# Turning quantised MLP weights on VectorE instead of TensorE in a fused transformer layer

## The diff under test

The codes are loaded so that each 32 x 32 block of a weight lies where its transpose is wanted (four transfers per chunk, one for each 32 partitions). VectorE transposes all 32 x 32 blocks of a chunk in one instruction (`flip`), ScalarE copies the high part from SBUF and GpSimd, not VectorE, subtracts for the low part. The scales are loaded in the new order and those of gate and up are moved once by 16 small TensorE products (`scale_turn`). Two unpacking steps take a tensor of shift amounts in place of a constant. The hidden channels of the normalised rows are permuted to match (`norm2`). At the start, the products that sum the weights' squares stand ahead of the key rope products, and one latent product comes later. The step lists are new.

```diff
             for i in range(4):
+                r = slice(32 * i, 32 * i + 32)
+                for m, s in enumerate((gate_s, up_s)):
+                    sp.dma_start(SG[r, m, :].rearrange("p (t b) -> p t b", b=8),
+                                 s[512 * i:512 * i + 512, :].rearrange("(t a) b -> a t b", a=32))\
+                        .then_inc(ld_s, 16)
...
             def load_codes(q):
-                if m < 2:
-                    sp.dma_start(CODES[a].rearrange("p (n w) -> p n w", n=4),
-                                 (gw, uw)[m][:, 4 * c:4 * c + 4, :]).then_inc(ld_raw[a], 16)
+                for i in range(4):
+                    r = RAW[32 * i:32 * i + 32, a, :]
+                    if m < 2:
+                        w = (gate_w, up_w)[m][512 * c:512 * c + 512, 32 * i:32 * i + 32]
+                        sp.dma_start(r.rearrange("p (t w) -> p t w", w=32),
+                                     w.rearrange("(t b) w -> b t w", b=32)).then_inc(ld_raw[a], 16)
...
             # GpSimd
+            def flip_low(q):
+                pool.wait_ge(s_whl, q + 1)
+                nc.gpsimd.tensor_tensor(flipped(q, 1), TURNED[q // 8], flipped(q, 0), ALU.subtract)\
+                    .then_inc(s_wll, 1)
             # ScalarE
-            def whi(j):
-                act.wait_ge(s_wax, j + 1)
-                    nc.scalar.activation((WG, WU)[m][0][:, k, 512 * c:512 * c + 512], src,
-                                         ACT.Copy).then_inc(s_whl, 1)
+            def flip_high(q):
+                act.wait_ge(s_flip, q + 1)
+                nc.scalar.activation(flipped(q, 0), TURNED[q // 8], ACT.Copy).then_inc(s_whl, 1)
             # TensorE, start
             latent(0, 0)
-            columns(1)
             pe.wait_ge(s_sq, 3)
             nc.tensor.matmul(bank(7, 3), ones[:, :], NF[:, 0:3], start=True, stop=True)\
                 .then_inc(s_nsum, 1)
+            columns(1)
             latent(1, 0)
             pe.wait_ge(s_kr2, 4)
             pe.wait_ge(s_xt2, 2)
-            key_rope(0)
             pe.wait_ge(s_sq, 6)
             for i, c in ((3, 4), (4, 4), (5, 5)):
                 mm = nc.tensor.matmul(PS[:, 7, c:c + 1], ones[:, :], NF[:, i:i + 1],
                                       start=i != 4, stop=i != 3)
             mm.then_inc(s_nsum, 1)
+            key_rope(0)
             key_rope(1)
-            latent(0, 1)
...
-            def wjob(j):
-                for a in range(4):
-                    if m < 2:
-                        src = DQ[:, q % 2, 256 * a + 128 * k:256 * a + 128 * k + 128]
-                    mm = nc.tensor.transpose(PS[:, aux_bank("weights", j), 128 * a:128 * a + 128],
-                                             src, ident[:, :])
-                mm.then_inc(s_wax, 1)
+            def scale_turn():
+                for c in range(4):
+                    for i in range(4):
+                        mm = nc.tensor.matmul(o[32 * i:32 * i + 32, c, :, :],
+                                              ident[:, 32 * c:32 * c + 32],
+                                              s[:, :, :, 2 * i:2 * i + 2], start=True, stop=True,
+                                              tile_position=(0, 32 * i), skip_group_check=True)
+                mm.then_inc(s_gp, 1)
...
             pe.wait_ge(s_ex, 2 * NQ)
-            pe.wait_ge(s_wfr, len(WJOBS))
+            pe.wait_ge(s_wll, len(CHUNKS))
             # VectorE
-                    link(V_.tensor_scalar(t, y, 0x00070007, 9, ALU.bitwise_and,
-                                          ALU.logical_shift_left))
+                    link(V_.scalar_tensor_tensor(out=t, in0=y, scalar=0x00070007, in1=by(0),
+                                                 op0=ALU.bitwise_and, op1=ALU.logical_shift_left))
-                    link(V_.tensor_scalar(y, y, 0x00080008, 12, ALU.bitwise_and,
-                                          ALU.logical_shift_left))
+                    link(V_.scalar_tensor_tensor(out=y, in0=y, scalar=0x00080008, in1=by(1),
+                                                 op0=ALU.bitwise_and, op1=ALU.logical_shift_left))
-            def wlo(j):
-                    V_.tensor_tensor(w[1][:, k, cols], src, w[0][:, k, cols], ALU.subtract)\
-                        .then_inc(s_wfr, 1)
+            def flip(q):
+                dve.wait_ge(s_deq, q + 1)
+                if q:
+                    dve.wait_ge(s_wll, q)
+                V_.transpose(out=DQ[:, 1, :], in_=DQ[:, 0, :]).then_inc(s_flip, 1)
```

More of the change, by code:

```diff
@@ L66, in layer_kernel @@
         BITS = sb("BITS", [128, 512], I32)
+        SHIFT = sb("SHIFT", [128, 2], I32)
         DQ = sb("DQ", [128, 2, 1024])
@@ L195, in layer_kernel @@
         s_nl = sem("s_nl")
-        s_wax = sem("s_wax")
+        s_gp = sem("s_gp")
+        s_gx = sem("s_gx")
+        s_flip = sem("s_flip")
         s_whl = sem("s_whl")
-        s_wfr = sem("s_wfr")
+        s_wll = sem("s_wll")
         s_rot = sem("s_rot")
@@ L284, in layer_kernel @@
         LOAD_STEP = 10
[L285 to L289, removed]
[7 rows of a table removed]
[L297 to L304, removed]
+        JOB_STEPS = [0, 0, 0, 0, 0, 0, 0, 0, 0, 0, 0, 0, 11, 12, 15, 19, 20, 22, 23, 26, 27, 30, 31,
+            35, 59, 59, 59, 63, 67, 67, 68, 71, 73, 74, 75, 76, 103, 105, 107, 111, 114, 115, 116,
+            119, 119, 120, 122, 127]
+        QHI_STEPS = [0, 0, 0, 0, 21, 27, 31, 39, 67, 71, 78, 79, 115, 119, 124, 127]
+        UNIT_STEPS = [0, 0, 0, 0, 0, 0, 0, 0, 0, 0, 0, 0, 0, 0, 1, 2, 2, 3, 3, 3, 3, 3, 3, 4, 5, 5,
[7 rows of a table added]
+        SHIFT_STEPS = [0, 13, 45, 61, 90, 110, 139, 157]
+        VALUE_STEPS = [0, 0]
+        SPLIT_STEPS = [3, 3, 4, 5, 5, 8]
+        SCALE_STEPS = [14, 19, 20, 36]
+        SPREAD_STEPS = [38, 51, 88, 90, 130, 135, 143, 148, 152, 162, 166, 170]
+        DEQUANT_STEPS = [42, 56, 93, 107, 132, 143, 147, 151, 159, 163, 171, 173]
+        FLIP_STEPS = [47, 64, 104, 111, 143, 148, 152, 159, 164, 167, 174, 178]
         assert len(JOB_STEPS) == 6 * GROUPS and len(UNIT_STEPS) == len(UNITS)
@@ L310, in layer_kernel @@
         CHUNKS = [(m, c) for m in range(2) for c in range(4)] + [(2, c) for c in range(4)]
-        WJOBS = [(m, c, k) for m, c in CHUNKS for k in range(2)]
         EARLY = [("R", 2), ("S", 2), ("N", 2)]
@@ L340, in layer_kernel @@
             AUX += [("unit", u) for u in at(UNIT_STEPS, t, UNITS_UPTO[0])]
-            AUX += [("weights", j) for j in at(WJOB_STEPS, t)]
             AUX += [("shift", n) for n in at(SHIFT_STEPS, t, 1)]
@@ L344, in layer_kernel @@
                 AUX += [("scale", 0)]
+            if t == SCALE_STEPS[3]:
+                AUX += [("turn", 0)]
         AUX_BANK = [5 + (i + 1) % 3 if i < TURNS else 7 for i in range(len(AUX))]
@@ L393, in value_bank, with flipped @@
             return 1 + v if v < 2 else aux_bank("values", v)
+        TURNED = [DQ[:, 1, :].rearrange("p (t k b) -> p t k b", t=16, k=2),
+                  DQ[:, 1, :].rearrange("p (j t b) -> p j t b", j=2, t=16)]
+        def flipped(q, part):
+            m, c = CHUNKS[q]
+            if m < 2:
+                w = (WG, WU)[m][part].rearrange("p k (t i b) -> p t k i b", t=NT, i=4)
+                return w[:, :, :, c, :]
+            return WD[part][:, :, 64 * c:64 * c + 64].rearrange("p t (j b) -> p j t b", j=2)
         PARTS = [slice(0, 2), slice(2, PR)]
@@ L433, in _ @@
             sp.dma_start(WO[:, :, :], w_o.rearrange("(k p) e -> p k e", p=128)).then_inc(ld_wo, 16)
[L434 to L442, removed]
+            for i in range(4):
[4 more added lines that the diff above has]
+                        .then_inc(ld_s, 16)
+                sp.dma_start(SG[r, 2, :].rearrange("p (j t) -> p j t", j=8),
+                             down_s[:, 16 * i:16 * i + 16].rearrange("(j b) t -> b j t", b=32))\
+                    .then_inc(ld_s, 16)
             def load_codes(q):
@@ L449, in load_codes @@
                     sp.wait_ge(s_deq, q - 1)
-                if m < 2:
-                    sp.dma_start(CODES[a].rearrange("p (n w) -> p n w", n=4),
-                                 (gw, uw)[m][:, 4 * c:4 * c + 4, :]).then_inc(ld_raw[a], 16)
-                else:
-                    sp.dma_start(CODES[a], dw[:, c // 2, 512 * (c % 2):512 * (c % 2 + 1)])\
-                        .then_inc(ld_raw[a], 16)
+                for i in range(4):
+                    r = RAW[32 * i:32 * i + 32, a, :]
+                    if m < 2:
+                        w = (gate_w, up_w)[m][512 * c:512 * c + 512, 32 * i:32 * i + 32]
+                        sp.dma_start(r.rearrange("p (t w) -> p t w", w=32),
+                                     w.rearrange("(t b) w -> b t w", b=32)).then_inc(ld_raw[a], 16)
+                    else:
+                        w = down_w[64 * c:64 * c + 64, 256 * i:256 * i + 256]
+                        sp.dma_start(r.rearrange("p (j w) -> p j w", w=256),
+                                     w.rearrange("(j b) w -> b j w", b=32)).then_inc(ld_raw[a], 16)
```

(119 more changed lines are left out.)

2 lines of the change are left out of this document (removed), and 14 rows, old and new, of the table UNIT_STEPS.

## The program it belongs to

```python
# x: (1, 1024, 256) fp32; 16 heads, latent width 128, 64 nope + 64 rope channels, 16 value channels
def attn(x):
    c_kv, x_dq = x @ W_dkv, x @ W_dq
    k_rope = rope(x @ W_kr)
    q_nope = einsum('bsk,hkc->bhsc', x_dq, W_qc)
    q_rope = rope(einsum('bsk,hkr->bhsr', x_dq, W_qr))
    k_nope = einsum('bsk,hkc->bhsc', c_kv, W_uk)
    v      = einsum('bsk,hkd->bhsd', c_kv, W_uv)
    score  = causal(q_nope @ k_nope^T + q_rope @ k_rope^T)
    return merge_heads(softmax(score / 4) @ v) @ W_o

def ffn(x):       # weights are 4-bit codes, two per int32, with one scale per block of 32
    Wg, Wu = dequant(gate_w, gate_s), dequant(up_w, up_s)     # 2048 x 256
    Wd     = dequant(down_w, down_s)                          # 256 x 2048
    return (gelu(x @ Wg.T) * (x @ Wu.T)) @ Wd.T

x = x + layernorm(attn(layernorm(x)))
x = x + layernorm(ffn(layernorm(x)))
```

## The kernel as it stood

| what | before |
|---|---|
| time, median of 3 | 443.72 us |
| profiled execution, time / span | 443.2 / 441.3 us |
| TensorE matmul busy | 406.7 us (92%) |
| TensorE weight load busy | 210.1 us (48%) |
| VectorE busy | 301.4 us (68%) |
| ScalarE busy | 227.5 us (52%) |
| GpSimd busy | 175.2 us (40%) |
| mean granted TensorE clock | 0.988 |
| chain that ended last, by engine | TensorE 67%, VectorE 23%, ScalarE 4%, issue 3% |

### Its profile

One profiled execution on the slowest core, in us unless ns is written; L12 is line 12 of the kernel. 1 busy time (PEld: TensorE's weight loads), 2 busy tenths in 40 slices (PEclk: granted clock), 3 DMA queues, 4 the chain that ended last, 5 costly groups with the idle time before them and its releaser, 6 DMA issues.

```text
span 441.3 us, 7482 instructions
## 1 busy us (share of the span) xinstructions
PE 406.7 (92%) x2691; PEld 210.1 (48%) x2691; DVE 301.4 (68%) x591; ACT 227.5 (52%) x350; POOL 175.2 (40%) x212
## 2 busy tenths in 40 slices
PE   2887799999999999999999979999999999999992
PEld 1334344334354334454344545554666666556661
DVE  5397799538993279863499978565677765676654
ACT  3554564664357744558545356555434455544451
POOL 3342353245332555245444452452433433244433
PEclk9998999999999999999999989999999999999998
DMA  9945563446012562026620010000000000000001
GB/s 216 234 88 139 123 163 66 107 96 144 26 25 48 138 150 48 1 58 175 150 73 26 25 49 24 2 0 1 2 0 2 0 2 0 1 12 25 12 1 48
DMA packets 37251, 27.61 MB, mean 63 GB/s; under 512 B 16224, under 2 KB 31328, under 8 KB 37216
## 3 DMA queue, kind: packets, MB, share of 16 engines
q1 hardware_dynamic: 32256, 25.57, 24.2%
q10 hardware_dynamic: 4960, 1.57, 1.8%
HBM read 8.26 MB, written 1.05 MB: 21 GB/s over the span
## 4 chain that ended last, share of the span: by engine, by line
PE 67%; DVE 23%; ACT 4%; issue 3%; POOL 1%; DMA 1%; DVEq 0%; ACTq 0%
PE PS L1002 13%; PE PS L1006 12%; PE PS L1004 12%; DVE MXB L1543 9%; PE PS L1357 9%; PE PS L1221 5%; PE PS L1152 4%; PE PS L1186 2%; PE PS L1103 2%; DVE RAW L1612 2%; DVE BITS L1616 1%; ACT PT L873 1%; PE PS L1268 1%; DVE RAW L1621 1%; PE PS L1158 1%
## 5 line engine op out<-in xcount | busy, mean ns | idle before, releaser
L873 ACT ACTIVATE PT<-PS,nrm 128x1024 f32<-128x1024 f32 (+3 forms) x96 | 86.0, 899 | 71.6 <-PE PS L1006 71.3
L1543 DVE TENSOR_REDUCE MXB<-PS 128x1 f32<-128x512 f32 (+3 forms) x152 | 91.2, 655 | 16.5 <-PE PS L1158 13.3
L722 POOL TENSOR_TENSOR QQ<-PT,QQ 128x512 f16<-128x512 f32 x32 | 37.1, 1158 | 84.8 <-ACT QQ L982 84.8
L1002 PE MATMUL PS<-QQ,KK 128*128 128x512 f16 (+3 forms) x192 | 62.7, 329 | 0.0
L1006 PE MATMUL PS<-QQ,KK 128*128 128x512 f16 (+3 forms) x192 | 62.2, 326 | 0.0
L1004 PE MATMUL PS<-QQ,KK 128*128 128x512 f16 (+3 forms) x192 | 62.2, 326 | 0.0
L1152 PE MATMUL PS<-KK,QQ 128*128 128x512 f16 (+3 forms) x192 | 50.9, 330 | 9.1 <-issue 3.0
L676 POOL TENSOR_SCALAR_AFFINE_SELECT PT<-PT 128x256 f32<-128x256 f32 x64 | 28.4, 446 | 68.9 <-ACT PT L873 68.5
L968 ACT ACTIVATE PT<-PS,SM 128x512 f32<-128x512 f32 x32 | 22.0, 687 | 58.7 <-PE PS L1006 58.7
L1357 PE MATMUL PS<-WP,QQ 128*128 128x256 f16 x384 | 47.2, 273 | 0.7 <-ACT QQ L982 0.5
L1357 PEld LDWEIGHTS PS<-WP,QQ 128*128 128x128 f16 x384 | 37.4, 98 | 11.9 <-ACT QQ L982 0.8
(11 more groups left out here) (199 smaller groups left out, 765.2 us busy)
## 6 DMA issues: line engine op xcount, KB each, us to landing
KK<-KST SPq DMA_DIRECT2D x28, 128.0 KB, 2.4
STG<-STG SPq DMA_DIRECT2D x48, 64.0 KB, 2.0
QQ<-QN SPq DMA_DIRECT2D x24, 128.0 KB, 2.3
QQ<-WP SPq DMA_DIRECT2D x24, 128.0 KB, 2.3
KK<-KR SPq DMA_DIRECT2D x8, 256.0 KB, 4.2
QQ<-QN SPq DMA_DIRECT2D x16, 64.0 KB, 2.0
QQ<-WP SPq DMA_DIRECT2D x16, 64.0 KB, 2.0
RAW<-L_ffn_gate_W_packed_dram SPq DMA_DIRECT2D x4, 256.0 KB, 3.3
```

The costliest lines, as they stand in the source:

```text
L722: nc.gpsimd.tensor_tensor(IH[:, k % 3, 1, :], itr[:, k % 2, :], IH[:, k % 3, 0, :], ALU.subtract).then_inc(m_lo, 1)
L873: nc.scalar.activation(PT[:, k % 2, 2 * p:2 * p + 2, 0:w], PS[:, 2 * p:2 * p + 2, 0:w], ACT.Exp, scale=ESC).then_inc(s_ex, 1)
L1002: nc.tensor.matmul(out_, lhs[0], rhs[0], start=start, stop=False, skip_group_check=not check)
L1543: V_.tensor_reduce(MXB[:, n % 2, part, s, h0:h0 + nh], bank(aux_bank("unit", u), nh * (k1 - k0)).rearrange("p (h t) -> p h t", h=nh), AX.X ...
```

## Measured

Run time went up by 2.6%.

The changed kernel took 455.46 us (median, 454.58 to 457.1), beside 444.08 us for the kernel before on the same chip: a ratio of 1.0261, with a 95% interval of 1.0224 to 1.0298. It is 11.6 us slower. The profiled execution has a span of 455.4 us. (The attention loop has 192 steps; the 180 given above was a slip.)

A forecast was written before the change was run, and what follows sets the result against it. TensorE was taken as the bound from 75 to 310 us, except near 230 to 262. Sum: 443.7 - 16.4 (TensorE relief) + 5 (relief lost there) - 1.2 (start) = 431.1, so 431 us, range 424 to 439.

The forecast's parts named there:

- TensorE is the bound from 75 to 310 us: Weight preparation beside attention: TensorE, busy 225.6 of 235 us, sets the pace, except from 230 to 262 us.
- a relief of 16 us: TensorE in the attention: 96 turns removed (0.214 us each, 20.5 us), scale products added (4.1 us), net about 16 us.
- Unpacking adds at most 9.5 us to VectorE.: Two unpacking steps per chunk on VectorE: two-tensor form at 815 ns against 420 ns, at most 9.5 us more.
- GpSimd gains twelve subtractions, but has slack.: GpSimd during weight preparation: twelve added subtractions fit into its slack; no time was charged for them.
- The transposes: VectorE: twelve block transposes, at most 1.38 us each, 16.6 us in all, replace 24 subtractions of 690 ns, also 16.6.
- The scale turn: TensorE: 16 small fp32 products turning the scales, each showing as two, 32 times 0.128, or 4.1 us added.
- The start: Kernel start: weight sums no longer stand behind the first key rope products, 1.94 us on the chain; 1.2 us gain counted.
- The way to the other side: Whole attention stage: VectorE becomes the bound through a serial chain per chunk, about 5 us of waits, 448 us; slower 0.07.

## Looking back

### Why the prediction was wrong

It forecast 431 us, 13 us faster; the change made the kernel 11.6 us slower (444.08 to 455.46 us). The main cause: VectorE, which sets the pace of the last third of the attention, got 22.4 us more unpacking time (30.5 to 52.9 us), and most of that is standing still for GpSimd. TensorE's weight loads waited 23.9 us for VectorE's row maxima from 75 to 310 us, where they had waited 9.7. When the two unpacking steps got their constant-shift form back, 5.8 us returned (449.21 us). When GpSimd's new subtraction was replaced by a memset, with VectorE's program untouched, 8.2 us returned (446.20 us). With both, 10.1 us returned and the kernel took 443.26 us, a ratio of 1.0033 to the kernel before. (The us returned are counted beside the kernel before of the same set, 442.8 us, where the changed kernel stands at 454.4.)

**"TensorE is the bound from 75 to 310 us", and a relief of 16 us.** This step failed first, in the bound and in the size. In the kernel before, with the four fp32 turns of each weight job replaced by one light product (the MLP weights are then ones), 5 to 6 us of TensorE went and the time fell by 1.9 us (ratio 0.9956, 0.9933 to 0.9979). About a third came back, so TensorE was the bound only in part. The reading behind the step was the busy time of 225.6 in 235 us. Matmul spans overlap and their ends are modelled, so such a share says how closely matmuls follow each other, not how little room is left. The weight loads were busy for only 107.0 of the 235 us, and the list of waits had them held 23.2 us by the softmax exponentials and 9.7 by VectorE's maxima in that stretch (23.7 and 10.6 with the light product). The Trainium skill, "Perfetto Trace Analysis", section "Identifying the Most-Contended Engine", calls the matmul share a poor measure and points, among others, to the share of weight loads instead; this case agrees, 96% against 46%.

The size: a turn was priced at 0.214 us, from eight turns that began at 257.87 us. Around them the granted clock was 0.54 (last column but two), most of it at the lower of its two levels, after TensorE had stood 2.4 us for VectorE:

```profile
256.50:260.00 3.50, 3.36 (x23) 2.82 (x23) 2.80 (x6) 1.74 (x4) 1.68 (x1) 0.54 0.23 75
```

At full clock (1.00 from 127 to 133 us) four turns hold TensorE for 0.43 us until the next product begins, 0.11 each:

```profile
129.84 0.60 PE L1103 MATMUL PS<-ident,DQ 128*128 128x128 f32 x4
130.27 0.27 PE L1002 MATMUL PS<-QQ,KK 128*128 128x256 f16 x1
```

From the first turn of a job to the next other product the 96 turns held TensorE for 13.1 us, not the 20.5 that the sum takes.

**"Unpacking adds at most 9.5 us to VectorE."** The mis-sized term. The form costs what was allowed for: a step takes 0.69 us when nothing else runs, 0.27 more than its 0.42 before, 6.5 us for 24 steps. Nearly all of the other 15.9 of the 22.4 us is waiting: eleven of the 24 steps began while a GpSimd scaling or subtraction ran, ended about 0.55 us after it and took 1.4 to 2.5 us, 16.4 us above 0.69 in all, where the kernel before had few such cases. The bound was taken from a mean of 815 ns, and that mean already held such cases: ten of those twelve instructions took 0.68 us, one 0.96 and one 2.02. The two-tensor form put alone into the kernel before cost 5.0 us (448.32 us), with steps of 0.73 and 0.87 us, because there GpSimd had less to do.

**"GpSimd gains twelve subtractions, but has slack."** It has, but its idle share was the wrong thing to look at. The subtractions are 27.8 us (2.1 to 2.6 each), and a transpose frees the buffer for the next scaling, so that scaling and subtraction run as one block of 4.7 us just as VectorE turns to unpacking. GpSimd's causal selections stand behind that block too: TensorE's weight loads waited 5.6 us for them, 1.1 before, and from 263.8 to 270.2 us the chain that ended last runs through scaling, subtraction and selections. A memset in place of the subtractions, which took 0.95 us and reads nothing from SBUF, brought back 8.2 us. The Trainium skill, "SBUF — State Buffer", section "Who interferes with whom", has two-input VectorE instructions contend with GpSimd instructions that read SBUF, not with those that only write it. The trace agrees: in that run three changed steps began during a memset and took 0.69 us, as alone, and the mean of the second changed step fell from 1.39 to 0.93 us. How the 8.2 us divide between VectorE's steps and the selections that now come sooner, no run shows.

**The transposes.** Here the prediction was right: 1.234 us each, 14.8 us in all, where 1.38 and 16.6 were allowed, in place of subtractions of 0.69 us. As a trade between these two VectorE gains 1.5 us.

**The scale turn.** It was put at 4.1 us of TensorE; the 32 products that the trace shows for the 16 count 0.7 us of busy time.

**The start.** The sums did come earlier and VectorE was ready for the first group 1.4 us sooner (a memset ahead of the loop at 46.3 instead of 47.7 us). But TensorE then stood 1.9 us before the first scores and went on at a mean granted clock of 0.71 from 50 to 54 us, partly at the lower of its two levels, and the first exponential began at 56.4 instead of 52.5 us. The gain of 1.2 us didn't come. Nor is the start a large part of the loss: by step 16 the lag was 0.2 us (77.39 against 77.18), and with the constant shift and the memset the exponentials of step 136 came 0.6 us before those of the kernel before (230.72 against 231.36), from the same start. No run tested the start by itself.

**The clock.** The prediction left it out. TensorE, which stood longer, was granted 0.80 of full clock from 250 to 275 us, where the kernel before had 0.93. What this cost, no run separates. It isn't the main cause: with the two-tensor form alone in the kernel before, the granted clock was 1.00 in that stretch, and 5.0 us were lost all the same; and of the changed kernel's four executions the slowest, 457.1 us, had the highest mean clock, 0.973 beside 0.962 to 0.965.

**The way to the other side.** The prediction named it, with VectorE as the bound over the whole attention stage, at 448 us. The bound was right for the last third, the mechanism wrong in the main: it was not a serial chain ending at the MLP's first product (the last weight part was ready at 304.7 us, while exponentials went on to 312), but instructions that stood still.

### What to carry to other kernels

Before work is moved off TensorE, look at what holds its weight loads, not at its matmul share, and read the price of a product where the granted clock is that of the stretch in question: here 0.21 us for a turn at 0.54 and 0.11 at 1.00. When work moves to GpSimd, list the VectorE instructions with two SBUF inputs, or with one and a constant, that will run beside it; price them as their own time plus the rest of the GpSimd operation they meet, and look at the longest instruction of a group, not at the mean. A step that reads PSUM beside the same operation ran at its usual pace.

### What was not expected of the hardware

How exactly the two engines take turns. A two-tensor VectorE step that begins during a GpSimd scaling or subtraction ends about 0.55 us after it, and the form with a constant is held as well and ends about 0.28 us after it (2.29 us two-tensor, 2.23 us with a constant, against 0.69 and 0.43 alone). A GpSimd memset, which reads nothing, holds only the form with a constant: two-tensor steps begun beside it took 0.69 us, while three steps with a constant, held by a scaling and then the memset, took 2.91 us. GpSimd's next operation waits in its turn for the VectorE step just released: the subtraction behind a scaling took 2.57 us where it takes 2.13 undisturbed, 0.44 more, and with the shorter constant-shift step only 2.30, 0.17 more. The Trainium skill, "SBUF — State Buffer", section "Who interferes with whom", says that whichever issues first has the shared ports for its whole instruction and the other blocks fully; the rows agree in both directions.
